# A fused two-layer transformer on one core: where the first attention divides by its denominators

**Trace summary.** The page is one execution under the profiler, slowest core; times in us unless marked ns, Lnnn a source line. Parts: engine busy times, 40 slices in busy tenths (PEclk is TensorE's granted clock), DMA queues, the critical chain, the costliest instruction groups (busy, mean ns, idle before and its releaser), DMA issues.

```text
span 1009.0 us, 17889 instructions
## 1 busy us (share of the span) xinstructions
PE 883.3 (88%) x5826; PEld 420.4 (42%) x5826; DVE 720.1 (71%) x1539; ACT 552.5 (55%) x655; POOL 428.4 (42%) x814
## 2 busy tenths in 40 slices
PE   6699999999999987669994797999999999988992
PEld 4222232232232354349992443333333434255661
DVE  6779999999998768744542589687888775445336
ACT  4488898898898732032221620456655556835441
POOL 3144443443443560037885330233433343725772
PEclk8599999999999999979996858599999999989996
DMA  5401011011020040216765333722232015121333
GB/s 182 136 1 48 1 48 47 0 47 47 0 89 1 2 148 21 69 26 169 191 144 103 114 117 112 196 61 75 71 97 74 22 49 174 42 76 42 122 94 102
DMA packets 74060, 79.69 MB, mean 79 GB/s; under 512 B 14904, under 2 KB 60824, under 8 KB 70520
## 3 DMA queue, kind: packets, MB, share of 16 engines
q1 hardware_dynamic: 65008, 67.51, 22.4%
q0 software_dynamic: 8128, 9.84, 4.6%
q10 hardware_dynamic: 864, 1.57, 0.4%
HBM read 57.23 MB, written 21.68 MB: 78 GB/s over the span
## 4 chain that ended last, share of the span: by engine, by line
PE 58%; DVE 26%; issue 8%; POOL 3%; ACT 3%; DMA 2%; DVEq 1%; SPq 0%; ACTq 0%; POOLq 0%
PE acc_ps L841 10%; PE acc_ps L1205 7%; DVE mx L570 7%; PE tail_ps L1142 5%; PE causal_ps L1185 5%; DVE R L1755 4%; PE causal_ps L1369 4%; DVE tails L1761 3%; PE causal_ps L803 3%; POOL moe_rows L2479 2%; PE causal_ps L814 2%; PE tail_ps L1386 2%; PE causal_ps L1039 2%; PE tail_ps L1039 2%; PE acc_ps L1049 1%
## 5 line engine op out<-in xcount | busy, mean ns | idle before, releaser
L1616 ACT ACTIVATE EX<-causal_ps 128x1024 f32<-128x1024 f32 (+1 forms) x154 | 140.5, 938 | 138.8 <-PE causal_ps L1185 138.5
L570 DVE TENSOR_REDUCE mx<-tail_ps 128x1 f32<-128x512 f32 x266 | 158.2, 633 | 45.6 <-PE tail_ps L1145 33.0
L1474 ACT ACTIVATE R<-R 128x2048 f32<-128x2048 f32 (+1 forms) x80 | 134.7, 1737 | 0.5 <-DVE R L1755 0.5
L1142 PE MATMUL tail_ps<-KM,QM 72*128 72x512 bf16 (+1 forms) x320 | 106.5, 354 | 6.6 <-DVE mx L570 2.5
L2521 POOL TENSOR_TENSOR pacer<-eps_ln 128x1 f32<-128x1 f32 x140 | 27.2, 194 | 188.4 <-ACT EX L1616 187.9
L1755 DVE TENSOR_SCALAR R<-causal_ps 128x1024 f32<-128x1024 f32 (+1 forms) x88 | 94.1, 1071 | 15.1 <-PE causal_ps L803 14.0
L1761 DVE TENSOR_REDUCE tails<-causal_ps 128x1 f32<-128x768 f32 (+4 forms) x96 | 92.9, 968 | 10.6 <-PE causal_ps L814 9.8
L1481 ACT ACTIVATE R<-R 128x1792 f32<-128x1792 f32 (+4 forms) x80 | 100.5, 1268 | 0.0
L1185 PE MATMUL causal_ps<-QE,KE 75*128 75x512 bf16 (+3 forms) x369 | 99.5, 342 | 0.8 <-ACT EX L1616 0.4
L2364 POOL TENSOR_TENSOR R<-R 128x512 f32<-128x512 f32 (+2 forms) x64 | 87.3, 1379 | 1.3
L1205 PE MATMUL acc_ps<-EX,VS 128*32 128x512 f32 (+3 forms) x768 | 84.3, 514 | 0.9 <-DVE EX L2273 0.6
(11 more groups left out here) (400 smaller groups left out, 1654.7 us busy)
## 6 DMA issues: line engine op xcount, KB each, us to landing
QS<-q_parts SPq DMA_DIRECT2D x8, 576.0 KB
KS<-k_parts SPq DMA_DIRECT2D x24, 192.0 KB
QM<-q_parts SPq DMA_DIRECT2D x8, 576.0 KB
KM<-k_parts SPq DMA_DIRECT2D x24, 192.0 KB
QE<-q_parts SPq DMA_DIRECT2D x8, 576.0 KB
KE<-k_parts SPq DMA_DIRECT2D x24, 192.0 KB
wg<-in_wg_t SPq DMA_DIRECT2D x16, 256.0 KB, 2.9
wu<-in_wu_t SPq DMA_DIRECT2D x16, 256.0 KB, 3.4
```

Of the source, the lines that this page charges most:

```text
L570: return reduce(mx[:, par, hh, o0:o0 + step * (cnt - 1) + 1:step], scores[:, 0:cnt * w].rearrange("p (c w) -> p c w", w=w), AX.X, op, **how)
L1142: mm = pe.matmul(slot[:, at:at + w], QM[0:ROWS, par, hh, i * P:(i + 1) * P], KM[0:ROWS, par, hh, k0:k0 + w], start=True, stop=not diag, sk ...
L1474: act.activation(R4[:, rp, h0:h0 + 2, 0:width], R1[:, rp, h0:h0 + 2, 0:width], ACT.Square).then_inc(squared, 1)
L1616: act.activation(EX[:, rp, hh, 0:width], slot[:, 0:width], ACT.Exp, scale=float(D) ** -0.5).then_inc(exp_done, 1)
```

**Old kernel.**

| what | value |
|---|---|
| time, median of 3 (lowest to highest) | 1016.48 us (1011.74 to 1018.78) |
| the profiled execution: time, span | 1010.99 us, 1009.0 us |
| busy share of the span: TensorE, VectorE, ScalarE, GpSimd | 88%, 71%, 55%, 42% |
| one quad of the first attention, steady | 38.10 us |
| VectorE, small operations of the norm in the quad at 166.3 us (L1801, L1807, L1809, L1811, L1813) | 0.18, 0.17, 0.23, 0.18, 0.18 us |
| VectorE, reciprocal (L1817) | 0.35 us |
| GpSimd, `take_v`, a copy of 128x256 | 0.39 us |

**Reference program.**

```python
s = jnp.einsum('bhtd,bhsd->bhts', q, k)
s = s - s.mean(axis=-1, keepdims=True)
mad = jnp.abs(s).mean(axis=-1, keepdims=True) + 1e-06
s = s / mad * score_gain
s = jnp.where(causal[None, None], s, jnp.asarray(-1000.0, s.dtype))
r = jnp.maximum(s, 0.0) ** POWER          # POWER = 4
att = r / (r.sum(axis=-1, keepdims=True) + 1e-06)
y = jnp.einsum('bhts,bhsd->bhtd', att, v)
...
x = _layernorm(x + y @ W_proj + b_proj)
```

**Change tried.** For all quads but the last, GpSimd works out the denominators, after its fourth powers of step 1 of the next quad, and the product into `Y`, after its fourth powers of step 2. VectorE keeps the lift and the reciprocal, which is moved to job 27, where it stood before; the small operations at jobs 20 to 26 and the product at job 28 leave it. For the last quad VectorE does all of it, as before. GpSimd's form has nine operations with waits between them, and three constants are prepared once on VectorE.

```diff
--- before.py
+++ after.py
@@ -130,7 +130,7 @@
 ORDER_OF = [sum(BY_ACT[i] == BY_ACT[j] for i in range(j)) for j in range(NJ)]
 TURN_AT, HELD = STEP_AT[2] + (2 - STEP_AT[2]) % 3, 2
 LIFT_AT = TURN_AT + 1
-NORM_AT, NORM_OPS = LIFT_AT + 2, 8
+NORM_AT, NORM_OPS = LIFT_AT + 9, 8
 EVAC_AT = RELU_AT[1, ACT_HEAD]
 SLOT = [n % 3 if n < TURN_AT else (n - TURN_AT) % 2 if n < TURN_AT + HELD else (n - TURN_AT - HELD + 2) % 3
         for n in range(NJ)]
@@ -266,6 +266,7 @@
         gain = sb("gain", [P, 1], F32, A)
         gain_sign = sb("gain_sign", [P, 1], F32, A)
         gain_inv = sb("gain_inv", [P, 1], F32, A)
+        norm_by = sb("norm_by", [P, 3], F32, A)
         gain_tmp = sb("gain_tmp", [P, 1], F32, A)
         k_sum = sb("k_sum", [P, 1], F32, A)
         k_mean = sb("k_mean", [P, 1], F32, A)
@@ -322,6 +323,7 @@
         normed = sem("normed")
         lifted = sem("lifted")
         norm_step = sem("norm_step")
+        pool_norm = sem("pool_norm")
         finish = sem("finish")
         first_full = sem("first_full")
         first_max = sem("first_max")
@@ -1743,6 +1745,9 @@
                                   ).then_inc(key_sums, 1)
             def take_corr():
                 dve.wait_ge(corr_full, B)
+                dve.tensor_scalar(norm_by[:, 0:1], gain_inv[:, :], 1.0 / T, None, ALU.mult)
+                dve.tensor_scalar(norm_by[:, 1:2], gain_inv[:, :], 1e-6, None, ALU.mult)
+                link(dve.memset(norm_by[:, 2:3], 1e-6))
                 for b in range(B):
                     ins = dve.tensor_copy(corr[:, b * (NQ // B):(b + 1) * (NQ // B), 0:KT - 1, :],
                                           acc_ps[:, b * BANK:b * BANK + (KT - 1) * H].rearrange(
@@ -1827,8 +1832,8 @@
                         lift(g - 1)
                     if j == STEP_AT[1] and first:
                         take_corr()
-                    if NORM_AT <= j <= NORM_AT + NORM_OPS and not first:
-                        normalise(g - 1, 1 - par, j - NORM_AT)
+                    if j == NORM_AT and not first:
+                        normalise(g - 1, 1 - par, NORM_OPS - 1)
                     if not BY_ACT[j]:
                         drain(g, par, j)
 
@@ -2345,7 +2350,7 @@
                 pool.tensor_copy(VS[:, par, :, :].rearrange("p i (h w) -> p i h w", w=VW)[:, :, :, 0:D],
                                  Y[:, :, heads].rearrange("p i (h d) -> p i h d", d=D)).then_inc(v_ready, 1)
 
-            def quad(g, par, last=False):
+            def quad(g, par, first=False, last=False):
                 for s in range(NS):
                     if s == 3 and not last:
 
@@ -2363,6 +2368,41 @@
                         pool.wait_ge(masked, n_masks + n + 1)
                         ins = pool.tensor_tensor(R4[:, rp, :, cols], R4[:, rp, :, cols], R4[:, rp, :, cols], ALU.mult)
                     ins.then_inc(fourth_pool, 1)
+                    if s == 1 and not first:
+                        denominators(g - 1, 1 - par)
+                    if s == 2 and not first:
+                        divide(g - 1)
+
+            def denominators(g, par):
+
+                sums, z, z2, z4, den, _ = [nrm[:, m, :].rearrange("p (i h) -> p i h", h=HQ) for m in range(6)]
+                corr_g = corr[:, g, :, :] if isinstance(g, int) else corr[:, bass.ds(g, 1), :, :].rearrange("p o i h -> p (o i) h")
+
+                by = [norm_by[:, m:m + 1].unsqueeze(2).broadcast_to([P, KT, HQ]) for m in range(3)]
+
+                def step(n, ins):
+                    ins.then_inc(norm_step, 1)
+                    pool.wait_ge(norm_step, NORM_OPS * g + n)
+                pool.wait_ge(corr_full, B + 1)
+                pool.wait_ge(lifted, g + 1)
+                pool.tensor_tensor(z2, raised[:, :, :, D + 1], raised[:, :, :, D + 1], ALU.add)
+                step(1, pool.tensor_tensor(sums, tails[:, par, :, :], corr_g, ALU.add))
+                step(2, pool.tensor_tensor(sums, sums, z2, ALU.add))
+                step(3, pool.tensor_tensor(z, sums, by[0], ALU.mult))
+                step(4, pool.tensor_tensor(z, z, by[1], ALU.add))
+                step(5, pool.tensor_tensor(z2, z, z, ALU.mult))
+                step(6, pool.tensor_tensor(z4, z2, z2, ALU.mult))
+                pool.tensor_tensor(z4, z4, by[2], ALU.mult).then_inc(pool_norm, 1)
+                pool.wait_ge(pool_norm, g + 1)
+                pool.tensor_tensor(den, z4, raised[:, :, :, D], ALU.add).then_inc(norm_step, 1)
+
+            def divide(g):
+
+                w = nrm[:, 5, :].rearrange("p (i h) -> p i h", h=HQ)
+                pool.wait_ge(norm_step, NORM_OPS * (g + 1))
+                heads = slice(HQ * D * g, HQ * D * (g + 1)) if isinstance(g, int) else bass.ds(g * (HQ * D), HQ * D)
+                pool.tensor_tensor(Y[:, :, heads].rearrange("p i (h d) -> p i h d", d=D), raised[:, :, :, 0:D],
+                                   w.unsqueeze(3).broadcast_to([P, KT, HQ, D]), ALU.mult).then_inc(normed, 1)
 
 
             def sum_later_keys(b):
@@ -2385,7 +2425,7 @@
             take_v(0, 0)
             sum_later_keys(1)
             pool.wait_ge(v_sb, B)
-            quad(0, 0)
+            quad(0, 0, first=True)
             pool.wait_ge(x_in, 16)
             pool.wait_ge(w_in, 16 * 2)
             pool.tensor_tensor(X[:, :, 0:P], X[:, :, 0:P], YT[:, 0, 0:P].unsqueeze(1).broadcast_to([P, NT, P]),
```

**Effect.** Run time stayed within half a per cent, down by 0.41%.

The changed kernel takes 1010.8 us (median of 20 runs, 1006.97 to 1015.29) against 1015.45 us for the kernel before, timed beside it: a ratio of 0.9959 with a 95% interval of 0.9946 to 0.9973, about 4.2 us faster. A second series of the same kernel gave 0.9957 (0.9942 to 0.9973).

A forecast was written before the change was run, and what follows sets the result against it. The prediction took TensorE as the nearer limit, almost balanced with VectorE. A gain of 0.4 us a quad over seven quads, about 3 us, gave 1013.5 us, 8 times in 10 between 1006 and 1019 us.

The forecast's parts named there:

- TensorE is closer to its limit; of 3.2 us taken off VectorE, only a fraction comes back.: Steady quad: TensorE busy 36.67 of 38.10 us, VectorE 35.44; freed VectorE would mostly wait for TensorE.
- The 0.4 us: Gain assumed for each of seven steady quads, about 3 us in all.
- the bound of 1.43 us: All of TensorE's idle time in a steady quad, taken as the most gainable; 10 us in seven quads.
- The hole I see is 0.13 us, perhaps 0.2.: TensorE's pause from 184.83 to 184.96 us, the one hole seen where the removed work stood on the chain.
- The change takes 3.2 us off VectorE.: Two operations, the product and five small ones leave VectorE in each of seven quads: 22 us in all.
- GpSimd's nine operations take about 3 us and fit; the product, below 1 us, fits.: GpSimd idles 3.89 us before step 2's fourth powers, for the nine, and 2.09 us after, for the product.
- The reciprocal may wait some tenths.: VectorE's reciprocal may wait some tenths of a us for GpSimd's denominators, where there is slack.
- Twice as long a chain on GpSimd gives 1027 us.: Strongest contrary case: GpSimd's chain doubles and the reciprocal holds VectorE 2 to 3 us; slower by over 1%: chance 0.06.
- The named stall: In that contrary case, drains held up by VectorE's reciprocal stall TensorE by 1.5 us a quad.
- the sum: Predicted gain: 0.4 us a quad in seven quads of the first attention, about 3 us.

The follow-up runs named there:

- VectorE's work put back: Changed kernel, with VectorE also redoing the old small operations and old product at their old places on spare tiles: quad 38.10 us, 1015.33 us, ratio 0.9999.

**Why the prediction was right, and where its reasons were not.**

The main cause of the gain that could be found: in each quad one hole of 0.34 us on TensorE closes, because VectorE's final product of 0.83 us (the one that goes into `Y`) is no longer there. It ran beside GpSimd's 3 us of multiplying and just ahead of the drains on which TensorE waited. With only the product moved to GpSimd the quad took 37.76 us, the changed kernel's figure; with only the denominators moved it took 38.10 us, that of the kernel before. From the first to the eighth lift of sums the attention shrank from 254.17 to 252.05 us, by about six times 0.34 us: in the last quad TensorE meets a wait of 0.32 us for GpSimd's fourth powers instead. That is half of the measured 4.2 us. The other half lies behind the attention, and no run shows its cause.

- **"TensorE is closer to its limit; of 3.2 us taken off VectorE, only a fraction comes back."** Right. A quad gave 0.34 us where 0.4 was assumed. The 0.4 us was a choice between the hole of 0.13 to 0.2 us that was seen and the bound of 1.43 us, not worked out, so that it came so near is in part luck. The holes in steps 0 and 1 (0.52 and 0.37 us the largest) stayed within 0.01 us; VectorE's work there was not touched, and VectorE idles for 0.66 us ahead of them, so a lead isn't carried into them, as was argued.
- **"The hole I see is 0.13 us, perhaps 0.2."** Too small. It was taken from the modelled end of one fill to the start of the next, but a fill that doesn't wait starts 0.16 us before that end, as the changed kernel shows. From start to start the distance went from 0.73 to 0.43 us, and with 0.04 us at the fill in front that is the 0.34 us.
- **"The change takes 3.2 us off VectorE."** As a cause this is wrong. VectorE's busy time fell by 1.9 us (35.44 to 33.51), in part because the records of operations that follow each other overlap by about 0.1 us. And the amount doesn't matter: with the whole norm left on VectorE and the product done three jobs later, the quad also took 37.76 us. Half of the product's 0.83 us was GpSimd's doing: with GpSimd's multiplications of that step cut from 3.07 to 0.36 us, the product took 0.47 us at its old place and the quad 37.76 us. The prediction compared durations without asking who ran beside them.
- **"GpSimd's nine operations take about 3 us and fit; the product, below 1 us, fits."** Right: 2.7 us and 0.63 us. With that work left out on both engines the quad was still 37.76 us.
- **"The reciprocal may wait some tenths."** It did not wait.
- **"Twice as long a chain on GpSimd gives 1027 us."** With nine more operations on GpSimd the kernel took 1027.5 us, but the agreement is luck. The named stall, TensorE held by the drains behind VectorE's reciprocal, was put at 1.5 us a quad and cost 0.42 us. Another 1.0 us came from TensorE's wait for GpSimd's own fourth powers of step 2, which started late, and 1.5 us in each of four of six quads from a lowered clock (0.96 on average over the quad). The fourth powers have the smaller margin, about 1.4 us: with six more operations TensorE waited for them alone.
- **What the sum left out.** It had the attention alone, which explains 2.1 of the 4.2 us; so that 3 us lies near 4.2 us is in part luck as well. In the profiles a group of four matmuls of the next stage takes 1.84 us at full clock in the changed kernel and 3.53 us in the kernel before, where the granted clock fell, and that stage is 1.6 us shorter. Added up this would make 3.7 us, but the sum is not shown to hold. The kernel with the later product has the same attention without the full clock there, and timed twice it was 0.9986 and 0.9994 of the kernel before, while the change timed twice was 0.9959 and 0.9957; the intervals overlap (0.9961 to 1.0026 against 0.9942 to 0.9973). Twelve executions of it fell into six of 1006.2 to 1012.6 us and six of 1016.6 to 1019.0 us, so executions of one program differ by more than this, and with VectorE's work put back the full clock in that group came with no gain in time (0.9999 of the kernel before). Further on, single profiles differ by more (from the first expert stage's end to the second attention's first scores 38.2 us before and 45.9 after, where the clock is often low); no cause was sought in those.

**What to carry to other kernels.**

When an engine with small jobs shares a stretch with another that streams through SBUF, look at the duration of the same operation in a quiet place before moving work to another engine: here a factor of two in one operation was the whole effect in the attention, and three places later in the same queue it was gone. Measure a hole on the limiting engine from start to start, against the same instructions without it: their records overlap when nothing waits, so the pause between end and start shows only a part. Before work is added to an engine that seems idle, find its next result that the limiting engine wants, and count from there; 1.9 us more on an engine that is busy for half of the time cost 0.5 us a quad.

**What the runs showed of the hardware beyond what was expected.**

- VectorE's product of 128x256 fp32 elements from SBUF to SBUF takes 0.42 us when GpSimd is idle, and 0.83, 0.97 or 1.27 us while GpSimd multiplies in SBUF. The rows look as if it waited for the GpSimd instruction that is running: GpSimd's first multiplication of the step takes 1.04 us, and the product ended 0.27 to 0.28 us behind it, at 183.04 us in the kernel before (GpSimd from 181.72 us), at 182.80 us with the denominators alone on GpSimd (from 181.49 us) and at 184.13 us with VectorE's work put back (from 182.81 us). With GpSimd's multiplications cut, it took 0.47 us and ended 0.28 us behind a GpSimd copy of 0.40 us. GpSimd's pair of multiplications took 3.07 us with such a product beside it and 2.89 us without. A 128x32 operation with two tensors and a constant took 0.21 us in the last quad with GpSimd idle and, in a steady quad, 0.82 us beside a GpSimd multiplication and 0.60 us beside GpSimd's masking of a diagonal tile, and it ended with these (within 0.07 us). The Trainium skill, "SBUF — State Buffer", section "Who interferes with whom", says that a VectorE instruction with two SBUF inputs contends with a GpSimd instruction that reads SBUF, and that the ports which the two engines share are an exclusive lock. These rows agree. The same section says that a VectorE instruction with at most one SBUF input, outside the modes that use two ports, does not contend. The reciprocal, with one, agrees: 0.35 us beside GpSimd's masking (181.26 us before) and 0.35 us in the last quad with GpSimd idle.
- VectorE's drains out of PSUM did not suffer: the relu of 1024 columns took 1.21 us at 182.96 us in the kernel before, with GpSimd multiplying, and 1.21 us at 178.67 us, with GpSimd idle.
- Small operations on GpSimd, 128x32 fp32 each and each waited for, follow every 0.32 us (0.24 us of work), and the product takes 0.63 us there, in this case less than it took VectorE.
- TensorE's granted clock can fall to half in the first attention too. With one tail sum moved it fell in a slice of 3 us in which TensorE was busy for 2.17 us, and stayed at half for about 9 us in a quad that then took 42.25 us; three other quads of the same kernel kept the full clock and took 38.32 to 38.36 us. In the changed kernel the slices of 3 us from 122 and from 125 us, 2.45 and 2.54 us busy, kept it, and so did all profiled steady quads of the kernel before and of the changed one. What decides it is not shown.
